# The front steps of a state-space stage at other places between its scan units

### What does this kernel compute?

```python
def _mamba(x, in_w, cw, cb, xw, dtw, dtb, A_log, Dp, ow):
    u, z = jnp.split(x @ in_w, 2, axis=-1)
    up = jnp.pad(u, ((0, 0), (K - 1, 0), (0, 0)))
    u = jax.nn.silu(cb + sum((up[:, k:k + L, :] * cw[:, k] for k in range(K))))
    dbl = u @ xw
    dt = jax.nn.softplus(dbl[..., :DT_RANK] @ dtw + dtb)
    Bm, Cm = dbl[..., DT_RANK:DT_RANK + D_STATE], dbl[..., DT_RANK + D_STATE:]
    A = -jnp.exp(A_log)
    # scan over time: h = exp(dt * A) * h + (dt * u) * Bm ; y = sum over states of h * Cm
    y = _selective_scan(u, dt, A, Bm, Cm, Dp)      # + u * Dp
    return (y * jax.nn.silu(z)) @ ow

def _forward(x, ...):
    for i in range(4):
        x = x + _mamba(_layer_norm(x, norm_w[i], norm_b[i]), ...)
    return _layer_norm(x, fn_w, fn_b)
```

### What does the change do?

Only the table of places changes. Numbers are units within a segment; a number from 64 up lies in the next segment. No instruction is added or taken away, and the order of the front steps through the two banks stays.

```diff
     GATE_AT = 5
-    OUT_AT = (59, 59)
-    REST_AT = 7
-    ADD_AT = (8, 13)
-    STATS_AT = (8, 9, 12, 13)
-    AGGREGATE_AT = (13,)
-    DEVIATION_AT = (16,)
-    SHIFTS_AT = (14,)
-    NORMALIZE_AT = (16, 16, 16, 16)
-    TURN_AT = (17, 18)
+    OUT_AT = (58, 61)
+    REST_AT = 6
+    ADD_AT = (7, 12)
+    STATS_AT = (7, 7, 12, 12)
+    AGGREGATE_AT = (12,)
+    DEVIATION_AT = (15,)
+    SHIFTS_AT = (13,)
+    NORMALIZE_AT = (15, 15, 15, 17)
+    TURN_AT = (16, 18)
     ROWS_AT = (18, 18)
-    UP_AT = (19, 22, 22, 23)
-    COPY_U_AT = (21, 24, 25, 27)
-    HEAD_AT = (45,)
-    CV_AT = (26, 26, 32, 33)
-    GATE_U_AT = (32, 38)
-    XP_AT = (37,)
-    ROWS_OF_X_AT = (42,)
-    DECAYS_AT = (45,)
-    DTP_AT = (41, 41, 41, 43)
+    UP_AT = (20, 21, 21, 21)
+    COPY_U_AT = (21, 23, 23, 29)
+    HEAD_AT = (42,)
+    CV_AT = (24, 26, 27, 32)
+    GATE_U_AT = (32, 39)
+    XP_AT = (35,)
+    ROWS_OF_X_AT = (41,)
+    DECAYS_AT = (55,)
+    DTP_AT = (36, 39, 41, 48)
     STEP_AT = (44, 48)
-    DTU_AT = (49, 49, 56, 65)
-    ZP_AT = (49, 51, 51, 51)
-    COPY_Z_AT = (50, 56, 59, 59)
+    DTU_AT = (51, 51, 58, 69)
+    ZP_AT = (50, 52, 52, 56)
+    COPY_Z_AT = (50, 54, 56, 58)
     GATE_Z_AT = (59,)
-    TAPS_AT = (16, 21, 21, 23)
-    SKIPS_AT = (64,)
+    TAPS_AT = (21, 21, 21, 21)
+    SKIPS_AT = (60,)
```

### Where does the old version spend its time?

How to read it: one execution, slowest core, us unless ns; L and a number is a source line. 1 busy time by engine, 2 the same in 40 slices (tenths; PEclk the granted TensorE clock), 3 DMA queues, 4 the chain that set the end, 5 groups by cost and what they waited for, 6 DMA issues and landing times. The chain is left out here.

```text
span 1890.1 us, 19215 instructions; the slowest of 8 cores (1860.2 to 1890.1 us)
## 1 busy us (share of the span) xinstructions
PE 1474.6 (78%) x6048; PEld 788.6 (42%) x6048; DVE 1329.0 (70%) x1985; ACT 894.4 (47%) x1568; POOL 1105.6 (58%) x660
## 2 busy tenths in 40 slices
PE   5685877768597687854699678887899999889768
PEld 2222222222232223220344443333788888446557
DVE  2899999999998999989834647772744444456442
ACT  4785777857686686854342423555111111213320
POOL 1999999999999999999720230111646554000000
PEclk9687988778787787875678767998799999889889
DMA  5766374554547364555000065200311100580000
GB/s 122 165 127 148 76 173 96 128 130 105 136 102 174 78 153 112 110 134 122 11 12 0 1 149 68 35 1 9 108 42 34 67 34 1 145 207 5 26 1 6
DMA packets 89190, 158.52 MB, mean 84 GB/s; under 512 B 24655, under 2 KB 46082, under 8 KB 88706
## 3 DMA queue, kind: packets, MB, share of 16 engines
q1 hardware_dynamic: 88610, 156.51, 35.7%
q10 hardware_dynamic: 480, 0.79, 0.3%
HBM read 133.25 MB, written 23.72 MB: 83 GB/s over the span
## 5 line engine op out<-in xcount | busy, mean ns | idle before, releaser
L756 POOL TENSOR_TENSOR arena<-arena 128x1024 f32<-128x1024 f32 x256 | 597.9, 2361 | 13.4 <-DMA arena<-mb_dt_rows 9.5
L1029 DVE TENSOR_TENSOR_SCAN psum<-psum,arena 128x512 f32<-128x512 f32 x320 | 391.2, 1243 | 26.4 <-POOL arena L756 11.1
L916 ACT ACTIVATE psum<-arena 128x512 f32<-128x512 f32 x512 | 339.2, 684 | 146.1 <-DVE arena L992 131.8
L1127 PE MATMUL psum<-arena 128*32 128x512 f32 x1024 | 186.8, 819 | 173.0 <-POOL arena L732 151.8
L1029 DVE TENSOR_TENSOR_SCAN arena<-psum,arena 128x512 f32<-128x512 f32 x192 | 238.5, 1243 | 35.2 <-POOL arena L756 20.4
L732 POOL TENSOR_TENSOR arena<-arena 128x1024 f32<-128x1024 f32 x96 | 226.1, 2355 | 15.8 <-DVE arena L1029 8.7
L335 POOL TENSOR_TENSOR rounded<-arena,rounded 128x512 fp32r<-128x512 f32 (+1 forms) x88 | 151.8, 1732 | 123.6 <-DVE rounded L330 121.7
L992 DVE TENSOR_TENSOR arena<-psum,arena 128x512 f32<-128x512 f32 x320 | 214.3, 670 | 0.0
L382 PE MATMUL psum<-rounded 128*128 128x512 f32 (+1 forms) x512 | 174.6, 341 | 9.2 <-DVE arena L2174 3.3
L383 PE MATMUL psum<-rounded 128*128 128x512 f32 (+1 forms) x512 | 174.0, 340 | 0.0
L384 PE MATMUL psum<-rounded 128*128 128x512 f32 (+1 forms) x512 | 173.9, 340 | 0.0
(11 more groups left out here) (351 smaller groups left out, 2457.9 us busy)
## 6 DMA issues: line engine op xcount, KB each, us to landing
arena<-mb_dt_rows SPq DMA_DIRECT2D x124, 512.0 KB, 8.9
arena<-L_ffn_w SPq DMA_DIRECT2D x34, 512.0 KB, 5.5
mb_dt_rows<-arena SPq DMA_DIRECT2D x32, 512.0 KB, 8.5
arena<-mb_bc_rows SPq DMA_DIRECT2D x28, 512.0 KB, 11.2
arena<-f_parts SPq DMA_DIRECT2D x42, 128.0 KB, 6.9
arena<-L_attn_in_proj_w SPq DMA_DIRECT2D x4, 1024.0 KB, 13.9
f_parts<-arena SPq DMA_DIRECT2D x12, 256.0 KB, 7.4
arena<-l_k_parts SPq DMA_DIRECT2D x24, 128.0 KB, 4.4
```

The lines of the kernel that those rows point to most:

```text
L756: eng.tensor_tensor(drive[:, v % RD], dt_units[:, i % 2, j:j + 2, 1, :], bc_units[:, g % 2, 0, q:q + 1, :].to_broadcast([P, 2, BANK]), ALU ...
L916: eng.activation(state(u), dt_units[:, i % 2, j, 0, :], ACT.Exp, scale=a_neg[:, g // BLOCK % 2, p:p + 1]).then_inc(decay_ready, 1)
L1029: eng.tensor_tensor_scan(hidden(u), state(u), drive[:, u // 2 % RD, u % 2, :], first, ALU.mult, ALU.add).then_inc(scanned, 1)
L1127: mm = eng.matmul(ps[32 * k:32 * k + 32, Y + m % 2, :], sums, hc[:, (u - j + k) % RW, :], start=False, stop=q == NP - 1)
```

### What were the times without the change?

| | us |
|---|---|
| median of 3 runs (lowest, highest) | 1878.87 (1875.82, 1879.21) |
| profiled execution | 1891.92 |
| its span, slowest core | 1890.1 |
| spans of the 8 cores | 1860.2 to 1890.1 |

### Faster or slower?

The kernel needs nearly the same time, 0.47% less.

The kernel after takes 1873.14 us (median of 12 runs) where the kernel before, measured beside it, takes 1880.37; the ratio is 0.9953, with a 95% interval of 0.9934 to 0.9972. It is faster by 0.47%; 1884 us had been forecast. The profiled execution took 1870.17 us, its slowest core 1868.3.

A forecast was written before the change was run, and what follows sets the result against it. GpSimd was taken to set the pace; 3.6 us for the shift's hold plus 3 us for the taps made 6.6 us more at most, about 5 expected, giving 1884 us, range 1872 to 1892.

The forecast's parts named there:

- What bounds the stage: From 60 to 945 us GpSimd sets the pace; moving steps between units can only change its idle times, 3.9 and 15.8 us.
- The step that failed: Segments ending a block: shift held until GpSimd stops; at unit 13, scan 14 falls behind it, about 3.6 us more.
- the shift meets a pause of GpSimd: Three segments: the hold goes, with some 3.3 us of GpSimd's waits in each; 10 us, for 1869 us; faster 0.22.
- The other term, the taps: Unit 21: 16 copies, 6.2 us of ScalarE in one run, delay unit 22's decay some 1 us; 3 us over three segments.
- room here: TensorE: the spread projections move its waits, but it has room in this stage; no cost or gain given.

### Why was the prediction wrong: the shift did not have to wait for GpSimd to stop?

**The main cause.** The change is 0.47% faster (1873.14 against 1880.37 us) for two main reasons, and both are in 9 of the 23 moved entries of the table. With only the rest of the output projection, the additions, statistics, aggregate, deviation, shift, normalization and turn moved (the early steps), plus the output projection from (59, 59) to (58, 61), the kernel took 1870.00 us, a ratio of 0.9960 (0.9946 to 0.9973); the other 14 entries bring nothing that the times show. The first reason is one small VectorE instruction, the shift of the layer norm (128x4), which took over 2 us beside GpSimd's instructions in 17 of 24 cases before (8 cores, and the three segments that end a block: 2, 4 and 6), and in 1 of 24 after. The second is that VectorE's last gate waits 1.5 us for TensorE at the end of the stage instead of 5.0. A smaller third is that the last segment is 1.0 us shorter with the early steps moved, as a scan there waits less for decays that stand behind ScalarE's addition.

The clock is not the cause. With the nine entries moved the mean granted TensorE clock was 0.850 of full speed, where the kernel before had 0.845 beside it. The whole change raised it to 0.863, and its mean span is still only 0.5 us below that of the nine entries.

**What bounds the stage: right.** GpSimd sets the pace. When the shift takes under 2 us, a pair of segments (from the first scan of segment 2 to that of segment 4, and so on) takes 217.1 us in the kernel before, with the early steps moved, and with the shift made by ScalarE: the floor did not move, only how often it was left. GpSimd's idle time ahead of its drives and weightings fell from 19.7 to 12.6 us in one profile.

**The step that failed.** The prediction held that the shift must wait until GpSimd stops by itself, so that an earlier request gains nothing and, one unit earlier, leaves one more scan (1.2 us) behind the hold: 3.6 us more. That is one of two outcomes. A waiting shift ends where some GpSimd instruction ends, and how often it gets in there differs with what GpSimd does next. The six profiles in which VectorE makes the shift, on 8 cores each, have 274 shifts of over 0.2 us. They met these changes from one GpSimd instruction to the next, back to back (drives make the scans' input, weightings multiply by C):

| from, to | passed | held further |
|---|---|---|
| drive, drive | 98 | 2 |
| drive, small copy of the carries | 103 | 0 |
| drive, weighting | 11 | 12 |
| weighting, drive | 16 | 46 |

The 46 that were held between a weighting and a drive ended behind that drive, where GpSimd paused. At its old unit the shift came as a weighting began or shortly before, so it had to pass the change from weighting to drive, which held it in 13 of 17 cases before: 4.6 to 5.8 us each, and 4 us more for the pair of segments (221.1 against 217.1). One unit earlier, and with the statistics no longer waiting, it came about 0.9 us ahead of a change from drive to drive and took 0.95 us; with the early steps alone moved it came 0.1 us ahead of one and took 0.14. In the one case of the kernel after where that failed, it went as the prediction had described: the shift took 7.83 us, and GpSimd's wait grew from 1.30 to 2.48 us.

The evidence was in the profile before: of the instances of this instruction in segments 2, 4 and 6, four on two cores of the other die took 2.3 us, the length of one GpSimd instruction, and seven took less. The prediction read three instances on one core and made a rule of them. It did name, with a chance of 0.22 for a faster kernel, the rival "the shift meets a pause of GpSimd", and its 1869 us was closer than the 1884 forecast. That the size came close is in part luck: what the shift met was no pause, and nearly half of the gain came from the end of the stage, which the rival did not count.

All 274 waiting shifts ended 15 to 25 ns behind the end of a GpSimd instruction. The Trainium skill, SBUF — State Buffer, section "SBUF: two separate sides", says that VectorE, in an operation with two SBUF inputs, and a GpSimd operation that reads SBUF share a pair of ports as an exclusive lock, "not a bandwidth split": whichever starts first has it for the whole instruction. The shift reads two such inputs and GpSimd's products read SBUF, so the trace agrees as far as the ends go; the ports themselves show in no run here. If the waiting engine always got the next turn, the wait would be at most one GpSimd instruction, 2.36 us. But 4.6 and 7.83 us were measured, so a waiting VectorE instruction can lose the next turns as well.

**How much the holds (shifts of over 2 us) are worth.** Moving the early steps alone took 3.2 us off the mean span of the cores, and making the shift on ScalarE, with the old table, took 4.1 us off. The profiles had promised more: 2.4 us in each of three pairs, 7.2 us. The likeliest reading is that the profiled execution of before had more holds than most. Its mean span was 1873.4 us, 4.3 above the timed mean, of which a part lies behind the stage (943.4 us from the last gate to the end, against 940.2 in the profile after). The other executions left no trace, so this is inferred, not shown.

**The other term, the taps: not there.** Sixteen tap copies in one run at unit 21 were to cost 3 us. The prediction took 16 times the mean of 390 ns, 6.2 us of ScalarE; but the records overlap, and by the busy time of the group (20.0 us for 64) it is 5.0. With them and all the other spread steps the kernel has a mean span of 1861.0 us, and without them 1861.5. With the early steps at their old places the spread steps did cost something: with all but the early steps moved, the mean span was 1873.9 us against 1867.4 with the output projection alone moved. Even the five pairs of the former whose shift took under 2 us needed 217.9 us instead of 217.1, and on one core GpSimd's wait behind unit 21 was 1.3 us instead of 0.74. No run moved the taps alone, so which of the spread steps cost this stays open.

**What the prediction left out.** It gave TensorE "room here", which is true on average and false at the end of the stage. Both halves of the output projection stood between the end of a 7.29 us wait and the last sums in TensorE's order, and VectorE's gate waited 5.0 us (mean of 8 cores). Moving only that step cut the wait to 1.2 us on all cores, yet the kernel was hardly faster (ratio 0.9997, mean span 1.5 us less): in its profile 23 of 24 shifts took over 2 us, and the pairs of segments were 0.4 us longer each, which gave about a third of it back. With the early steps moved too, the mean span fell by 7.4 us, against 3.2 for the early steps alone.

**The parts do not add up, and that too is in part the shift.** Moving the early steps alone has a ratio of 0.9991, moving all the rest alone 1.0044, both together 0.9953. The rest, with the shift at its old place, had 19 of 24 shifts over 2 us and pairs of 220.5 us. The likely reading is that a step which moves VectorE against GpSimd by a fraction of a microsecond decides at which change of instruction the shift arrives; the pairs of segments explain only a part: with the rest moved they took 3.1 us more in all, but the mean span grew by 4.8 although the end of the stage saved 3.7. What decides it at a given change was not found: the hold happens with GpSimd's records 31 to 83 ns into each other, and passes do too.

### What carries over to other kernels?

If VectorE and GpSimd are both nearly full, look at the spread of the durations of each small VectorE instruction, on all cores, before trusting any: a 128x4 instruction that takes 0.14 us at one time and 4.6 at another is waiting inside its own record, and no list of waits shows it. Either place it where it meets two like GpSimd instructions in a row, or give it to another engine; ScalarE made this one for about 1 us a segment. And look at the last round of a pipelined stage by itself: work placed at the end of each round is hidden by the next one, except in the last.

### What did the runs show of the hardware?

- VectorE's shift (two SBUF inputs, 128x4, float32) takes 0.16 us in the start-up, beside an idle GpSimd, and up to 7.83 us beside GpSimd's 128x1024 products: there it was held past three ends of GpSimd instructions and got its turn when GpSimd paused.
- How often a waiting shift got its turn differed with the pair of GpSimd instructions: between two drives 98 of 100 passed, between a weighting and a drive 16 of 62. None of the 274 passed in the middle of one.
- VectorE's scans and weightings by C, which take one input from PSUM and one from SBUF, kept their durations (means of 1241 to 1245 and 668 to 673 ns on every core of all eight profiles).
